# A decoder layer on one core: attention in units of four heads, the causal mask on VectorE, and three smaller moves of work

**Profile.** How to read it: one execution, slowest core, us unless ns; L and a number is a source line. 1 busy time by engine, 2 the same in 40 slices (tenths; PEclk the granted TensorE clock), 3 DMA queues, 4 the chain that set the end, 5 groups by cost and what they waited for, 6 DMA issues and landing times.

```text
span 785.3 us, 13865 instructions
## 1 busy us (share of the span) xinstructions
PE 695.3 (89%) x4418; PEld 493.6 (63%) x4418; DVE 548.8 (70%) x944; ACT 401.5 (51%) x1075; POOL 379.3 (48%) x325
## 2 busy tenths in 40 slices
PE   1998999999999983879999999999679997999981
PEld 0676767676676761657777777777568883555430
DVE  4666586776758645688989889998758454555275
ACT  5878777787777781311222222222536760666433
POOL 0000303031230315759999999999324552454433
PEclk9999999999999996889999999999899999999996
DMA  9899999999990004026531323324029213444283
GB/s 343 346 287 276 267 152 142 141 141 143 141 139 20 1 1 117 4 61 125 119 105 60 120 60 71 109 61 135 7 42 215 67 68 95 141 137 128 98 265 134
DMA packets 64293, 99.81 MB, mean 127 GB/s; under 512 B 3776, under 2 KB 36544, under 8 KB 63744
## 3 DMA queue, kind: packets, MB, share of 16 engines
q1 hardware_dynamic: 45440, 64.85, 36.8%
q0 software_dynamic: 18816, 34.50, 17.1%
HBM read 91.94 MB, written 50.45 MB: 181 GB/s over the span
## 4 chain that ended last, share of the span: by engine, by line
PE 65%; DVE 16%; ACT 6%; issue 4%; DMA 3%; POOL 2%; SPq 2%; DVEq 0%; POOLq 0%; ACTq 0%
PE ps L1838 22%; PE ps L2028 5%; PE ps L1909 4%; PE ps L1653 4%; PE ps L1667 4%; PE ps L1680 4%; PE ps L1842 3%; PE ps L1621 3%; PE ps L2049 2%; DVE small L1029 2%; ACT probs L763 2%; PE ps L1882 2%; PE ps L2072 2%; PE ps L1657 2%; PE ps L1709 2%
## 5 line engine op out<-in xcount | busy, mean ns | idle before, releaser
L1838 PE MATMUL ps<-kvh,toep 128*128 128x512 f32 x558 | 181.9, 407 | 5.3 <-DVE kvl L1291 5.3
L878 ACT ACTIVATE kvh<-kv 128x1024 fp32r<-128x1024 f32 x64 | 54.2, 847 | 174.4 <-POOL kv L587 174.4
L1838 PEld LDWEIGHTS ps<-kvh,toep 128*128 128x128 f32 x558 | 104.7, 190 | 43.1 <-DVE kvl L1291 10.4
L587 POOL TENSOR_TENSOR kv<-x1T,ctxT 128x1024 f32 (+1 forms) x64 | 124.9, 1969 | 8.2 <-PE ps L1842 5.6
L1838 PE MATMUL ps<-kvl,toep 128*128 128x512 f32 x279 | 110.1, 394 | 0.0
L1125 DVE TENSOR_REDUCE small<-ps 128x2 f32<-128x256 f32 (+1 forms) x128 | 65.3, 552 | 59.1 <-PE ps L1657 59.1
L763 ACT ACTIVATE probs<-ps,small 128x128 f32<-128x128 f32 (+1 forms) x256 | 104.8, 441 | 2.6 <-DVE small L1132 1.4
L527 POOL TENSOR_TENSOR small<-small 128x2 f32<-128x2 f32 x7 | 4.9, 702 | 195.9 <-DVE small L1173 195.9
L1299 DVE TENSOR_TENSOR prod<-ps,ctxT 128x2048 f32<-128x2048 f32 x32 | 73.3, 2291 | 19.8 <-PE ps L1842 19.8
L771 ACT ACTIVATE probsT<-ps 128x384 f32<-128x384 f32 x128 | 56.0, 493 | 41.0 <-PE ps L1667 40.4
L1309 DVE TENSOR_REDUCE red<-prod 128x256 f32<-128x2048 f32 x32 | 73.2, 2286 | 2.3
(11 more groups left out here) (212 smaller groups left out, 1305.9 us busy)
## 6 DMA issues: line engine op xcount, KB each, us to landing
slot_dram<-kpad SPq DMA_DIRECT2D x1, 17476.0 KB, 147.2
toep_dram<-k_dram SPq DMA_DIRECT2D x1, 16384.0 KB, 69.4
toep<-toep_dram POOLq DMA_DIRECT2D x16, 1024.0 KB, 5.8
w<-w_t POOLq DMA_DIRECT2D x3, 2048.0 KB, 15.0
slot_x<-slot_dram SPq DMA_DIRECT2D x39, 128.5 KB, 2.1
ctxT<-ctx_t SPq DMA_DIRECT2D x1, 4096.0 KB, 29.8
yg<-y_dram SPq DMA_DIRECT2D x16, 256.0 KB, 3.0
out<-orow SPq DMA_DIRECT2D x16, 256.0 KB, 2.0
```

What stands on the lines that cost most here:

```text
L587: nc.gpsimd.tensor_tensor(kv[:, s, mc:mc + 2, :].rearrange("p c (b j i) -> p (c b) j i", b=B, i=FI), over_i(filter_cols(x1T, h)[:, rows, : ...
L1838: last = nc.tensor.matmul(bank(s * C + lc), toep[:, q, hh % 2, part, block_], moving[:, s, mc, :], start=mc == 0 and n == 0, stop=mc == lc ...
```

**Old kernel.**

| quantity | value |
|---|---|
| time, median of 3 | 786.66 us (785.39 to 787.97) |
| profiled execution, its own time | 786.89 us |
| span of the profile | 785.3 us |
| TensorE busy | 695.3 us (89%) |
| VectorE busy | 548.8 us (70%) |
| ScalarE busy | 401.5 us (51%) |
| GpSimd busy | 379.3 us (48%) |
| mean granted TensorE clock | 0.956 |

**Task.**

```python
def attention(x, w_qkv, w_proj):                     # 16 heads of 32
    qkv = bitlinear(x, w_qkv).reshape(B, N, 3, H, D)
    q, k, v = qkv[:, :, 0], qkv[:, :, 1], qkv[:, :, 2]
    attn = einsum('bnhd,bmhd->bhnm', q, k) * SCALE
    attn = softmax(where(causal, attn, NEG), axis=-1)
    out = einsum('bhnm,bmhd->bnhd', attn, v).reshape(B, N, C)
    return bitlinear(out, w_proj)                    # rounded to 8 bits per row, weights to -1, 0, 1
x = layernorm(x + attention(x))
kv = v[:, :, :, None, :] * x2[:, :, None, :, :]      # 32 filters, 8 x 8 products each; v from x, x2 from ctx
y = causal_convolution(kv, k) + kv * skip
x = layernorm(x + einsum('bhijl,bhil->bhjl', y, x1))
x = layernorm(x + shared_expert(x) + top2_of_8_experts(x))
```

**Patch.** Attention runs in four units of four heads per batch. The scores of a unit fill all four banks; the mask matmuls are gone. VectorE adds the mask (zeros for the left block of the second query tile), negates, writes the result to SBUF and takes the row minimum in one instruction per head and query tile; ScalarE exponentiates from SBUF in place, with scale -1. The next unit's scores wait for these VectorE instructions and no longer for the exponentials. The quantising of activations runs one batch further ahead, with a copy of the value scales; the pieces between the units are re-ordered. The store of x1 becomes a DMA issued by GpSimd. SyncE issues the filter loads. VectorE builds the first half of the first kv as soon as the first token tile is transposed, and TensorE transposes the second tile behind the first filter's high terms. TensorE loads the first 26 slot registers ahead of the experts.

```diff
+TAIL = {0: [("aT", 0), ("aT", 1)], 1: [("oqT", 0), ("oqT", 1)], 2: [("proj", 0), ("proj", 1)]}
+LAST = [("x1T", 0), ("x1T", 1)]
+OWN = {0: [("qk", 3)]}
+FRONT = {0: [("xqT", 0), ("rs", 0)], 1: [("qk", 0)], 2: [("qk", 1)], 3: [("qk", 2), ("v", 0), ("v", 1)]}
...
@@ SyncE
+            def load_filters(pair, q):
+                sp.dma_start(toep[:, q, :, :, :].rearrange("p h part f -> p (h part) f").bitcast(F32),
+                             toep_dram[ds(pair * 4, 4)].rearrange("h m f -> m h f")).then_inc(toep_in[q], 16)
+                sp.dma_start(diag_t[:, q, :, :],
+                             diag_dram[ds(pair * 2, 2)].rearrange("h m f -> m h f")).then_inc(toep_in[q], 16)
+            sp.wait_ge(pv_done, B * HEADS)
+            load_filters(0, 0)
+            load_filters(1, 1)
+            with sp.Fori(1, FH // 4) as r:
+                for q in range(2):
+                    sp.wait_ge(filtered, r * 4 + 2 * q - 2)
+                    load_filters(r * 2 + q, q)
...
@@ GpSimd
+            def x1_store(j):
+                pool.wait_ge(xn_ready, j + 1)
+                pool.dma_start(x1[:, ds(j * TB, TB), :], xn[:, :, :]).then_inc(x1_stored, 16)
...
-            build_kv(0, 0, False, (0,))
+            pool.wait_ge(kv_ready, 1)
+            pool.wait_ge(proj_ready, B * TB)
+            build_kv(0, 0, False, (2,))
             root1_tile(1)
-            build_kv(0, 0, False, (2,))
...
@@ ScalarE
+            def exps(b, q):
+                if q == STEPS:
+                    act.wait_ge(rowsum_used, b + 1)
+                for k in range(G):
+                    if k % 2 == 0:
+                        act.wait_ge(negmax_ready, (b * STEPS + q) * TB * G + (k + 2) * TB)
+                    head = q % STEPS * G + k
                     for t in range(TB):
                         lo, hi = (0, P) if t == 0 else (P, 3 * P)
-                        o = p % 4 * 4 + (k - k0) * 2 + t
+                        o = (q % 2 * G + k) * TB + t
                         last = nc.scalar.activation(
-                            probs[:, p % 4 // 2, k, lo:hi], ps[:, k, lo:hi], ACT.Exp, bias=negmax[:, o:o + 1],
+                            probs[:, q % 2, k, lo:hi], probs[:, q % 2, k, lo:hi], ACT.Exp, scale=-1.0,
+                            bias=negmax[:, o:o + 1],
                             accum_out=rowsum[:, t * HEADS + head:t * HEADS + head + 1])
+                    if k % 2 == 1:
+                        last.then_inc(probs_ready, 1)
...
-            def x1_store(j):
-                act.wait_ge(xn_ready, j + 1)
-                nc.scalar.activation(x1[:, ds(j * TB, TB), :], xn[:, :, :], ACT.Copy).then_inc(x1_stored, 1)
...
@@ VectorE
+            def maxima(b, q):
+                dve.wait_ge(scores_ready, b * STEPS + q + 1)
+                if not isinstance(b, int) or b * STEPS + q > 1:
+                    dve.wait_ge(pT_ready, (b * STEPS + q - 1) * G)
+                dve.sem_inc(dve_waited, 1)
+                for k in range(G):
+                    for t in range(TB):
+                        lo, hi = (0, P) if t == 0 else (P, 3 * P)
+                        o = (q % 2 * G + k) * TB + t
+                        nc.vector.tensor_tensor_reduce(
+                            probs[:, q % 2, k, lo:hi], ps[:, k, lo:hi],
+                            maskb[:, 1 - t:2, :].rearrange("p x n -> p (x n)"), -1.0, NO_MINIMUM, ALU.add, ALU.min,
+                            negmax[:, o:o + 1]).then_inc(negmax_ready, 1)
...
+            def build_first_kv():
+                dve.wait_ge(w_free[epilogue.side("x1T", 0)], epilogue.after("x1T", 0))
+                rows = slice(0, 2 * B)
+                nc.vector.tensor_tensor(kv[:, 0, 0:2, :].rearrange("p c (b j i) -> p (c b) j i", b=B, i=FI),
+                                        over_i(filter_cols(x1T, 0)[:, rows, :]),
+                                        over_j(filter_cols(ctxT, 0)[:, rows, :]), ALU.mult).then_inc(kv_ready, 1)
...
@@ TensorE
+            def score(b, q, w, before=None):
+                hg = q % STEPS
+                if not isinstance(b, int) or b * STEPS + q > 0:
+                    pe.wait_ge(negmax_ready, (b * STEPS + q) * TB * G)
...
                 for t in (1, 0):
                     lo, hi = (0, P) if t == 0 else (P, 3 * P)
-                    for g in range(k0, k1):
+                    for g in range(G):
                         rows = slice(g * DH, (g + 1) * DH)
-                        nc.tensor.matmul(ps[:, g, lo:hi], qkT[rows, hg, 0, t * P:(t + 1) * P],
-                                         qkT[rows, hg, 1, 0:(t + 1) * P], start=t == 1, stop=False)
-                for g in range(k0, k1):
-                    last = nc.tensor.matmul(ps[:, g, 0:4 * P].rearrange("p (x n) -> p x n", x=2)[:, :, 0:P],
-                                            identb[:, :], maskb[:, :].unsqueeze(1).to_broadcast([P, 2, P]),
-                                            start=False, stop=True)
+                        last = nc.tensor.matmul(ps[:, g, lo:hi], qkT[rows, hg, 0, t * P:(t + 1) * P],
+                                                qkT[rows, hg, 1, 0:(t + 1) * P], start=True, stop=True)
                 last.then_inc(scores_ready, 1)
...
+            def batch(b, first, final, before):
+                w = work_banks(b, first, final)
+                for q in range(STEPS):
+                    if q + 1 < STEPS or not final:
+                        score(b, q + 1, w, before)
+                    for k in range(G):
+                        transpose_probs(b, G * q + k, w)
+                    if q == 0:
+                        front_qk(3, w)
+                        if not first:
+                            transpose_attn(b - 1, w)
+                            pe.wait_ge(attnT_copied, b * 2)
+                        weigh(0, w)
+                        if not final:
+                            front_rows(b + 1, w)
+                            front_scales(b + 1, w)
+                    if q == 1:
+                        weigh(1, w)
+                        if not first:
+                            pe.wait_ge(oq_ready, b)
+                            for t in range(TB):
+                                transpose_oq(b - 1, t, w)
+                        if not final:
+                            front_qk(0, w)
+                    if q == 2:
+                        if not first:
+                            for t in range(TB):
+                                project(t, w)
+                        pe.wait_ge(attnT_copied, b * 2 + 1)
+                        weigh(2, w)
+                        if not final:
+                            front_qk(1, w)
...
+                    if q == 3:
+                        if not final:
+                            front_qk(2, w)
+                        weigh(3, w)
+                        if not final:
+                            for t in range(TB):
+                                front_v(t, w)
+                        if not first:
                             pe.wait_ge(xn_ready, b)
                             for t in range(TB):
                                 transpose_x1(b - 1, t, w)
...
+            pe.wait_ge(schedule_ready, 2)
+            experts = loaded(mybir.EngineType.PE, exptab, 0, CHUNK, E_N - 1)
+            experts += loaded(mybir.EngineType.PE, exptab, CHUNK, CHUNK, E_N - 1)
...
-            experts = loaded(mybir.EngineType.PE, exptab, 0, 1, E_N - 1)
...
-                    if c == 2 and s + 1 < SLOTS:
+                    if c == 2 and 2 * CHUNK <= s + 1 < SLOTS:
                         experts.extend(loaded(mybir.EngineType.PE, exptab, s + 1, 1, E_N - 1))
```

More of the change, by code:

```diff
@@ L19 @@
 MASKED = -9.0e15
+NO_MINIMUM = 3.0e38
 FH, FI = 32, 8
@@ L425, in loaded @@
         def loaded(engine, table, first, n, most):
-            return list(nc.values_load_multi_w_load_instructions(table[0:1, first:first + n], engines=[engine], min_val=0,
-                                                                 max_val=most)[1])
+            return list(nc.values_load_multi_w_load_instructions(
+                table[0:1, first:first + n], engines=[engine], min_val=0, max_val=most,
+                skip_runtime_bounds_check_because="both tables are sums of counts made on the chip, within bounds")[1])
         block = stack.enter_context(nc.Block())
@@ L618, in load_experts, with filter_step @@
                                src[e0:e1].rearrange("e (c p) o -> p (e c) o", p=P)).then_inc(sem_, 16)
-            def filter_step(h, s, more, first):
+            def filter_step(h, s, first):
                 build_kv(h + 2, s, True)
-                if more is not None and s == 1:
-                    load_filters(*more)
                 if not first:
@@ L793, in values @@
             def values(i, w):
+                inv = vinv if not isinstance(i, int) or i > 0 else xinv
                 for t in range(TB):
@@ L819, in x1T_copy @@
                                      ACT.Copy).then_inc(w_free[side], 1)
```

(129 more changed lines are left out.)

177 lines of the change are left out of this document (61 added, 116 removed).

**Forecast.** TensorE was taken to bound the eight attention batches. 786.7 us less 24 for attention, 5 for the hand-over to the filters and 0.7 for the slot registers made 757 us, with 742 to 778 as the range.

**Outcome.** The kernel now needs 5.4% less time.

The changed kernel takes 744.69 us (median of 4 runs, 743.4 to 745.44) against 787.32 us before (785.39 to 788.05): a ratio of 0.9461 with a 95% interval of 0.9437 to 0.9484, or 42.6 us less. The profiled execution has a span of 743.5 us against 785.3.

What follows compares the result with a forecast made beforehand.

Steps and rivals of the forecast that it cites:

- 24 us for attention: Attention: eight batches, each 3.0 us shorter, were to give 24 us.
- 5 for the hand-over: Between attention and filters: SyncE taking the filter loads and VectorE building half the first product were to give 5 us.
- 0.7 for the slot registers: Experts' slot registers: claimed to give under 1 us, entered in the sum as 0.7 us.
- The mask matmuls are 3.1 us of TensorE's batch, and taking them off makes it 29.9 us: Attention batch: mask matmuls off TensorE, 3.1 us, so its busy time falls from 33.0 to about 29.9 us.
- Hand-overs cost 1.3 us a batch: Attention batch: four-head units with one set of score banks lengthen each hand-over, leaving about 1.3 us of waits.
- 31.2 us were forecast for the period: Attention batch: TensorE's 29.9 us with about 1.3 us of waits makes about 31.2 us.
- VectorE rises to 27.4 us and stays under TensorE: Attention batch: 8.2 us of maxima become 11.2 us of fused instructions; VectorE rises from 24.4 to about 27.4 us.
- 0.42 and 0.28 us forecast: Attention masking on VectorE: estimated time of one fused add-and-minimum instruction, 0.42 us for 256 columns, 0.28 for 128.
- the filter stage does not move: Filters: the stage itself was claimed to keep its time, with no term in the sum.

**Why the prediction was right, and where its terms were not.**

The forecast was 757 us, between 742 and 778; 744.69 us were measured. The direction held, and the range by 2.7 us at its lower end. **The main cause of the 42.6 us is lighter work on TensorE in attention: with the scores issued pair by pair, each pair followed by its mask matmuls (besides the mask on VectorE), the changed kernel takes 767.1 us, 22.4 us more. The second is the run-time bounds check of the loaded registers: the kernel before without it, and nothing else changed, takes 774.64 us, 11.2 us less, and with the registers loaded ahead as well 771.5 us, 14.4 us less.** About 6 us are left, if the two add up, to the re-ordering, the hand-over to the filters and the rest. By stretches of the profile the three terms of the forecast, 24 us for attention, 5 for the hand-over and 0.7 for the slot registers, came out as 25.9, 3.4 (with 4.1 lost again in the filters) and 14.7. Attention is taken here up to VectorE's first scaling of the last batch's output: 296.1 us before, 270.3 in the changed kernel and 292.7 in the one with the scores by pairs and the mask put back, so 22.4 of its 25.9 us are TensorE's work.

- *The mask matmuls are 3.1 us of TensorE's batch, and taking them off makes it 29.9 us.* The wrong step. TensorE's busy time fell from 32.87 to 25.03 us. The mask itself is the smaller part: leaving it out of the kernel before took 2.0 us of busy time and 1.1 us off the period, 7.2 us off the time. The forecast had missed that four heads side by side take the time of two: scores of four heads 0.87 us against 0.85 for a pair, products 0.79 against 0.78. The scores of a head use 32 rows of the array, the products 32 columns. Issuing the scores of the changed kernel by pairs changed nothing (744.82 us; 0.88 us for the four); a one-column matmul over the whole array between the pairs made it 0.85 us for each pair, the period 32.0 us and the time 758.13 us, with the products by pairs too. In the kernel before every pair of scores stood alone, with the mask, products, transposes or q and k behind it, and with the mask alone left out a pair still took 0.85 us. Keeping the pairs apart costs 13.4 of the 22.4 us without any mask matmul, so the unit of four heads did more than the missing mask. Mask matmuls behind all four heads, in place of behind each pair, were not tried.
  The Trainium skill, "TensorE: Matmul & The Clock Gate", section "Why this matters for your kernels", states that matmuls with K=32 in distinct row groups run at the same time (3.07 times for four with 512 columns), and that 32-column outputs in distinct column groups do so too (2.38 times for three). The trace agrees that they run side by side, with 256 and 128 columns: a factor of 1.95 from two heads to four for the scores (2 x 0.85 / 0.87).
- *Hand-overs cost 1.3 us a batch.* Also wrong, the other way: 5.0 us. One set of score banks makes score, mask, exponential and transpose of a unit follow one another, and the chain goes through VectorE for about half of a batch. In one of these stretches TensorE was busy for 7.76 of 10.7 us, waited 2.09 us at the end, and then ran with a granted clock of 0.55 for 3.2 us, close to 1.2 GHz in place of 2.4: eight matmuls of q and k took 1.71 us there and 0.89 elsewhere, and the products of four heads 1.15 and 0.79. From 100 to 230 us the granted clock is 0.93 in the changed kernel and 1.00 in the one before, so a part of what the lighter work won goes to the lower clock; by the two pieces just named I estimate 1.2 us of this batch. The two errors, 4.9 us too much work and 3.7 us too little waiting, nearly cancel: 31.2 us were forecast for the period and 30.0 measured; 24 us for the whole of attention and 25.9 measured (25.8 and 3.6 less in the later batches, 3.5 more in the first). That the sum came so close is luck.
- *VectorE rises to 27.4 us and stays under TensorE.* Right in kind. Single instructions were well sized (0.42 and 0.28 us forecast, 419 and 283 ns measured), but they overlap, and VectorE stands at 25.4 us. It does share the chain, so "under TensorE" said less than it seemed.
- *The hand-over to the filters gives 5 us.* Wrong in its size and in its condition that the filter stage does not move. From the first scaling of the last batch to the first filter matmul 3.4 us came, and 4.1 were given back inside the filters, where TensorE waits 9.7 us for the second filter's low parts because VectorE now does both skip terms first: ScalarE and GpSimd were done with that filter's inputs at 298.4 us, and TensorE went on at 307.1. The kernel before waits 5.3 us once, at the third filter. The order of the skip terms was not tried by itself.
- *The slot registers give under 1 us.* The largest miss: the stretches that they touch are 14.7 us shorter, 11.2 in the experts and 3.5 ahead of them. The forecast gave no working for its term. Idle time of 21.8 us in 44 stretches stood at the weight loads of the up-projections, with nothing named as its cause. And it looked at the registers alone, while the check behind each load was what held the instruction stream: with the check alone left out, and each register still loaded one slot ahead in 0.30 us, the up-projections take 61.6 us in place of 72.7.

**What to carry to other kernels.**

Matmuls that use a part of the array's rows or columns are worth issuing together, here four heads in place of two, with nothing that takes the whole array between them; such a neighbour can cost more than its own time (0.11 us on the chain here, and 0.85 us for the second pair). Idle time put down to "issue" at the weight loads is a place to look for register work on the engine's own stream, a bounds check among it. When one engine's work shrinks by much, the period follows only as far as the hand-overs let it: read the chain of one batch and ask which of its pieces stand on it, since an engine with 5 us free (as TensorE here) can still bound each piece.

**What was not expected of the hardware.**

- The order of issue alone does not keep two pairs apart: 0.88 us for all 16 score pieces when issued pair by pair, 0.85 us for each pair when a one-column matmul over the whole array (0.11 us on the chain) stands between.
- A bounds check behind a one-register load (0.15 and 0.02 us of instructions) left the next weight load 0.58 us late. The load alone, 0.30 us in both kernels, let four weight loads follow at once in 0.59 us; 1.5 us of such idle time in 5 stretches remain over all 39 loads.
- A two-column VectorE instruction (L1035; L1031 of the kernel before, 169 ns there) took 0.96 us on the chain once in a batch of the changed kernel, while GpSimd was in a 1.97 us product on the same stretch. Whether that product was the reason was not tried.
